# Graph attention over edges on one Trainium2 core: two tiles of K|V rows by ScalarE, turned copies by VectorE

**Trace summary.** The page is one execution under the profiler, slowest core; times in us unless marked ns, Lnnn a source line. Parts: engine busy times, 40 slices in busy tenths (PEclk is TensorE's granted clock), DMA queues, the critical chain, the costliest instruction groups (busy, mean ns, idle before and its releaser), DMA issues.

```text
span 2076.5 us, 40007 instructions
## 1 busy us (share of the span) xinstructions
PE 1534.6 (74%) x9945; PEld 1252.3 (60%) x9945; DVE 1028.8 (50%) x2285; ACT 427.8 (21%) x1154; POOL 1559.1 (75%) x1660
## 2 busy tenths in 40 slices
PE   6987777777777777778677777777766776777776
PEld 4766566656655566666566556566655655556555
DVE  6766644545545445445444444444444444444444
ACT  3332221212222212112121111111111111111111
POOL 7777777777777777777777777777777777777775
PEclk9999987877788878777877777776777777777776
DMA  8624333333333333333333333333333333333332
GB/s 187 148 75 108 104 96 90 101 90 95 95 94 95 91 93 95 93 90 95 94 95 89 88 89 93 89 87 88 94 88 89 88 93 89 88 89 94 89 89 61
DMA packets 246473, 197.23 MB, mean 95 GB/s; under 512 B 151364, under 2 KB 218520, under 8 KB 246234
## 3 DMA queue, kind: packets, MB, share of 16 engines
q0 software_dynamic: 52768, 105.55, 19.8%
q10 hardware_dynamic: 62440, 55.47, 8.9%
q1 hardware_dynamic: 131151, 35.08, 7.6%
HBM read 179.48 MB, written 16.42 MB: 94 GB/s over the span
## 4 chain that ended last, share of the span: by engine, by line
POOL 36%; PE 19%; issue 18%; ACTq 12%; DVE 7%; ACT 3%; DMA 3%; SPq 2%; POOLq 0%; DVEq 0%
POOL acc L462 27%; POOL kv L462 9%; ACTq L321 7%; ACTq L314 3%; PE wide L1117 3%; PE wide L1124 3%; PE bank_pair L1067 3%; DVE msg L891 2%; PE bank_pair L1008 2%; PE bank_pair L1102 2%; DMA out<-out_win 2%; PE wide L1125 1%; PE wide L1119 1%; ACT onehotT L579 1%; ACTq L290 1%
## 5 line engine op out<-in xcount | busy, mean ns | idle before, releaser
L462 POOL DMA_INDIRECT acc<-kv_table,idx_slot x1185 | 1118.4, 944 | 361.2 <-issue 357.6
L462 POOL DMA_INDIRECT kv<-kv_table,idx_slot x384 | 362.3, 943 | 117.1 <-issue 116.5
L1117 PE MATMUL wide<-msg,onehot 128*64 128x64 f32 x1664 | 167.8, 255 | 352.2 <-DVE msg L891 336.2
L1117 PEld LDWEIGHTS wide<-msg,onehot 128*64 128x64 f32 x1664 | 136.8, 163 | 395.2 <-issue 334.5
L1067 PE MATMUL bank_pair<-w_edge,attrT 128*128 128x128 f32 x1664 | 322.9, 354 | 0.0
L1067 PEld LDWEIGHTS bank_pair<-w_edge,attrT 128*128 128x128 f32 x1664 | 274.2, 250 | 65.6 <-issue 65.6
L911 DVE TENSOR_TENSOR out_win<-wide,x_win 128x64 f32<-128x64 f32 x208 | 46.7, 225 | 493.8 <-ACT carry L591 231.8
L1102 PE MATMUL bank_pair<-q_win,onehotT 128*128 128x128 f32 x1664 | 291.0, 334 | 0.0
L1102 PEld LDWEIGHTS bank_pair<-q_win,onehotT 128*128 128x128 f32 x1664 | 275.6, 250 | 0.0
L1064 PE MATMUL bank_pair<-b,ones 3*128 3x512 bf16 x208 | 99.1, 476 | 159.9 <-ACT attrT L571 153.7
L591 ACT COPY carry<-wide 64x64 f32<-64x64 f32 x416 | 85.7, 206 | 623.0 <-PE wide L1119 427.5
(11 more groups left out here) (107 smaller groups left out, 1562.0 us busy)
## 6 DMA issues: line engine op xcount, KB each, us to landing
attr<-in_edge_attr ACTq DMA_DIRECT2D x207, 256.0 KB
acc<-kv_table ACTq DMA_DIRECT2D x1536, 0.5 KB
acc<-kv_table,idx_slot POOLq DMA_INDIRECT x1185
q_win<-q_table SPq DMA_DIRECT2D x416, 16.0 KB
x_win<-in_x SPq DMA_DIRECT2D x416, 16.0 KB
out<-out_win SPq DMA_DIRECT2D x416, 16.0 KB
kv<-kv_table,idx_slot POOLq DMA_INDIRECT x384
kv_table<-kvq_out SPq DMA_DIRECT2D x10, 560.0 KB
```

Source lines behind the costliest of these rows:

```text
L462: pool.indirect_dma_start(kv[k][:, t, :], None, kv_table, bass.IndirectOffsetOnAxis(idx_slot[k][:, t:t + 1], 0)).then_inc(kv_gathered[k], 16)
L1117: last = nc.tensor.matmul(win_ps[lower, :], onehot[k % HOT][:, g, 0, :], msg[k % 2][:, g, 0, :], start=g == 0, stop=first and g == G - 1)
```

**Timings so far.**

| | |
|---|---|
| time, median of 3 runs | 2078.12 us |
| profiled execution: time, span | 2078.35 us, 2076.5 us |
| GpSimd (POOL) busy | 1559.1 us, 75% of the span |
| TensorE matmuls (PE) busy | 1534.6 us, 74% |
| VectorE (DVE) busy | 1028.8 us, 50% |
| ScalarE (ACT) busy | 427.8 us, 21% |
| single rows fetched by ScalarE | 1536 DMAs of 0.5 KB |
| indirect DMAs of GpSimd from the K\|V table | 1569 |

**Task.**

```python
h = jnp.maximum(_layernorm(x, axis=-1), 0.0)
Qh, Kh, Vh = h @ WQ + bQ, h @ WK + bK, h @ WV + bV      # 8 heads of 8
Eh = edge_attr @ WE + bE
score = Kh[src] * Qh[dst] * inv_sqrt_d * Eh
score = jnp.exp(jnp.clip(score.sum(-1, keepdims=True), -5.0, 5.0))
msg = Vh[src] * score
out = x + jax.ops.segment_sum(msg, dst, num_segments=n)
```

**Modification.** ScalarE now fetches two tiles in each round, the last tile of slots 11 and 4, so that GpSimd leaves both out. It reads sixteen row numbers in each of the 16 supers and issues sixteen row DMAs, six before the exponential, four between it and the copies of the carry, six behind these; the first tile is fetched in supers 0 to 7, the second in supers 8 to 15 for the next round. The copies of the turned features and one-hots go from ScalarE to VectorE, between the shift matrices of a super and the messages of the super before. The next attribute load stays on ScalarE. (Old helper functions, which the kernel above shows, are cut from the diff.)

```diff
--- before.py
+++ after.py
@@ -73,9 +73,9 @@
 NWINDOW = -(-N // WINDOW)
 UNROLL = 16
 HOT = 4
-ROW_SLOT, ROW_TILE = 14, TILES - 1
-ROWS = 10
-ROW_TURNS = -(-P // ROWS)
+ROW_SLOTS, ROW_TILE = [11, 4], TILES - 1
+ROW_TURNS = UNROLL // len(ROW_SLOTS)
+ROWS = P // ROW_TURNS
 NITER = NSUPER // UNROLL
 STORE_LAG = 4
 assert GP * GQ == NGROUP and NITER * UNROLL == NSUPER and 0 < REPEATED < P
@@ -171,7 +171,7 @@
         SLOT = TILES * 2 * F
         SLOT_AT = {12: 0, 13: SLOT, 14: RW, 15: RW + SLOT, 4: 2 * RW, 5: 2 * RW + SLOT, 6: 3 * RW, 7: 3 * RW + SLOT,
                    8: 4 * RW, 9: 4 * RW + SLOT, 10: 5 * RW, 11: 5 * RW + SLOT}
-        row_idx = sb("row_idx", [1, P], I32)
+        row_idx = [sb(f"row_idx{n}", [1, P], I32) for n in range(len(ROW_SLOTS))]
         idx_slot = [sb(f"idx_slot{k}", [P, TILES], U32) for k in range(UNROLL)]
         kv = [sb(f"kv{k}", [P, TILES, 2 * F]) for k in range(4)]
         kv += [acc[:, SLOT_AT[k]:SLOT_AT[k] + SLOT].rearrange("p (t f) -> p t f", t=TILES) for k in range(4, UNROLL)]
@@ -226,7 +226,7 @@
 
         attr_loaded, q_loaded = sems("attr_loaded", 2), sems("q_loaded", 2)
         gather_begun, kv_gathered = sem("gather_begun"), sems("kv_gathered", UNROLL)
-        row_idx_loaded, rows_fetched, fetch_begun = sem("row_idx_loaded"), sem("rows_fetched"), sem("fetch_begun")
+        row_idx_loaded, rows_fetched, fetch_begun = sems("row_idx_loaded", len(ROW_SLOTS)), sems("rows_fetched", len(ROW_SLOTS)), sem("fetch_begun")
         idx_staged, onehot_built, ke_done, keq_done = (sem(n) for n in ("idx_staged", "onehot_built", "ke_done", "keq_done"))
         logits_done, clip_done, weight_done, msg_done, added = (sem(n) for n in ("logits_done", "clip_done", "weight_done", "msg_done", "added"))
         attrT_done, attrT_copied, onehotT_done, onehotT_copied = (sem(n) for n in ("attrT_done", "attrT_copied", "onehotT_done", "onehotT_copied"))
@@ -297,28 +297,7 @@
                           edge_attr[E - GROUP:E, :].rearrange("(p g) f -> p (g f)", g=G)).then_inc(attr_loaded[s], 16)
 
         def looped_tiles(k):
-            return [t for t in range(TILES) if k != ROW_SLOT or t != ROW_TILE]
-
...
         block = ctx.enter_context(nc.Block())
 
@@ -564,19 +543,9 @@
             for s in range(2):
                 load_attr(act, s * SUPER, s)
 
-            def turned(sup, k, slot_used, ahead=True, last=False):
...
+            def load_next_attr(sup, k):
                 act.wait_ge(attrT_done, sup + 1)
-                if slot_used:
-                    act.wait_ge(e_done, sup - 1)
-                nc.scalar.copy(attrT[k % 2][:], attrT_ps).then_inc(attrT_copied, 1)
-                if last:
-                    load_last_attr(act, k % 2)
-                elif ahead:
-                    load_attr(act, (sup + 2) * SUPER, k % 2)
-                act.wait_ge(onehotT_done, sup + 1)
-                if slot_used:
-                    act.wait_ge(qe_done, sup - 1)
-                nc.scalar.copy(onehotT[k % 2][:], onehotT_ps).then_inc(onehotT_copied, 1)
+                load_attr(act, (sup + 2) * SUPER, k % 2)
 
             def weights(sup, first):
                 act.wait_ge(clip_done, sup + 1)
@@ -590,37 +559,72 @@
                     rows = slice(half * WINDOW, (half + 1) * WINDOW)
                     nc.scalar.copy(carry[rows, :], win_ps[rows, :]).then_inc(carried, 1)
 
-            ROW_PARTS = [(0, 3), (3, 6), (6, ROWS)]
+            def load_row_idx(sup, n):
+                rows = src[bass.ds(sup * SUPER + GROUP, GROUP)].rearrange("(o p g) -> o p g", o=1, g=G)[:, :, G - 1]
+                with nc.allow_non_contiguous_dma("the sources of one tile"):
+                    act.dma_start(row_idx[n][:], rows).then_inc(row_idx_loaded[n], 16)
+
+            def load_next_row_idx(i, k):
+                if k == 0:
+                    load_row_idx(UNROLL * (i + 1) + ROW_SLOTS[1], 1)
+                if k == ROW_TURNS:
+                    load_row_idx(UNROLL * (i + 1) + ROW_SLOTS[0], 0)
+
+            def row_numbers(i, k, first, final):
+                n, part = k // ROW_TURNS, k % ROW_TURNS
+                if n == 0 and not first:
+                    sup, loads = UNROLL * i + ROW_SLOTS[0], i
+                elif n == 1 and not final:
+                    sup, loads = UNROLL * (i + 1) + ROW_SLOTS[1], i + 1
+                else:
+                    return []
+                if part == 0:
+                    act.wait_ge(row_idx_loaded[n], 16 * loads)
+                    act.sem_inc(fetch_begun, 1)
+                    act.wait_ge(msg_done, sup - UNROLL + 1)
+                    act.sem_inc(fetch_begun, 1)
+                return nc.values_load_multi_w_load_instructions(
+                    row_idx[n][:, part * ROWS:(part + 1) * ROWS], engines=(mybir.EngineType.Activation,), min_val=0, max_val=N - 1,
+                    skip_runtime_bounds_check_because="src holds row numbers of x")[1]
+
+            def fetch_rows(k, nodes, part_of):
+                n, row = k // ROW_TURNS, k % ROW_TURNS * ROWS
+                for r in range(*part_of) if nodes else []:
+                    act.dma_start(kv[ROW_SLOTS[n]][row + r:row + r + 1, ROW_TILE, :], kv_table[bass.ds(nodes[r], 1), :]
+                                  ).then_inc(rows_fetched[n], 16)
+
+            ROW_PARTS = [(0, 6), (6, 10), (10, ROWS)]
+
+            def finish(sup, i, k, first, final):
+                nodes = row_numbers(i, k, first, final)
+                fetch_rows(k, nodes, ROW_PARTS[0])
+                if not (first and k == 0):
+                    weights(sup - 1, first and k == 1)
+                fetch_rows(k, nodes, ROW_PARTS[1])
+                if not (first and k == 0):
+                    carry_on(sup - 1)
+                fetch_rows(k, nodes, ROW_PARTS[2])
 
             with act.If(any_outside(act) < 1):
                 for s in range(2):
                     act.wait_ge(kv_stored[s], 32 * (NCHUNK // 2))
-                load_row_idx(act, UNROLL + ROW_SLOT)
                 for k in range(UNROLL):
-                    turned(k, k, k >= 2)
-                    if k > 0:
-                        weights(k - 1, k == 1)
-                        carry_on(k - 1)
+                    load_next_attr(k, k)
+                    load_next_row_idx(0, k)
+                    finish(k, 0, k, True, False)
                 with act.Fori(1, NITER - 1) as i:
                     for k in range(UNROLL):
-                        turned(UNROLL * i + k, k, True)
-                        nodes = row_numbers(act, mybir.EngineType.Activation, i, k) if k < ROW_TURNS else []
-                        fetch_rows(act, k, nodes, ROW_PARTS[0])
-                        weights(UNROLL * i + k - 1, False)
-                        fetch_rows(act, k, nodes, ROW_PARTS[1])
-                        carry_on(UNROLL * i + k - 1)
-                        fetch_rows(act, k, nodes, ROW_PARTS[2])
-                        if k == ROW_TURNS:
-                            load_row_idx(act, UNROLL * (i + 1) + ROW_SLOT)
+                        load_next_attr(UNROLL * i + k, k)
+                        load_next_row_idx(i, k)
+                        finish(UNROLL * i + k, i, k, False, False)
                 for k in range(UNROLL):
                     sup = NSUPER - UNROLL + k
-                    turned(sup, k, True, k < UNROLL - 2, k == UNROLL - 3)
-                    nodes = row_numbers(act, mybir.EngineType.Activation, NITER - 1, k) if k < ROW_TURNS else []
-                    fetch_rows(act, k, nodes, ROW_PARTS[0])
-                    weights(sup - 1, False)
-                    fetch_rows(act, k, nodes, ROW_PARTS[1])
-                    carry_on(sup - 1)
-                    fetch_rows(act, k, nodes, ROW_PARTS[2])
+                    if k < UNROLL - 3:
+                        load_next_attr(sup, k)
+                    elif k == UNROLL - 3:
+                        act.wait_ge(attrT_done, sup + 1)
+                        load_last_attr(act, k % 2)
+                    finish(sup, NITER - 1, k, False, True)
                 weights(NSUPER - 1, False)
                 carry_on(NSUPER - 1)
             with act.Else():
@@ -863,9 +867,9 @@
 
                 if rounds is None:
                     wait_kept(dve, NCHUNK + k + 1)
-                elif fetches is not None and k == ROW_SLOT:
-                    dve.wait_ge(kv_gathered[k], 16 * (TILES - 1) * fetches + 16 * TILES)
-                    dve.wait_ge(rows_fetched, 16 * P * fetches)
+                elif fetches is not None and k in ROW_SLOTS:
+                    dve.wait_ge(kv_gathered[k], 16 * (TILES - 1) * fetches + (16 * TILES if k >= EARLY else 0))
+                    dve.wait_ge(rows_fetched[ROW_SLOTS.index(k)], 16 * P * fetches)
                 else:
                     dve.wait_ge(kv_gathered[k], 16 * (TILES * rounds - missing))
                 if not missing:
@@ -910,6 +914,16 @@
                     dve.wait_ge(win_stored[1], 16 * (sup - 1))
```

(15 more changed lines are left out.)

**Effect.** The edit cost 16.9% of the run time.

The changed kernel takes 2431.32 us (median of 4 runs, 2418.32 to 2438.04), 1.1691 times the time before [1.1673, 1.1709]; the increase is 353 us. Its profiled execution took 2418.32 us.

The account below looks back on a forecast made before the run. GpSimd was taken as the bound before, ScalarE's chain after: 9.1 + 1.95 + 1.0 - 0.85 = 11.2 us per super, so 192 x (11.2 - 9.9) = 250 us more, 2320 us, range 2150 to 2430 us.

Parts of the forecast that it names:

- The bound before and the worth of the gathers: GpSimd bounds the edge loop before; twelve gathers fewer at 1.248 us each would save 15 us if ScalarE keeps up.
- The time of a super after: On ScalarE's chain, a super with fetches takes about 11.2 us, and all sixteen of a round have them.
- 9.1 us, the mean of two: Starting time of a super with fetches before, from two lying 8.71 and 9.49 us apart by their sums' starts.
- five more DMAs on the chain and six more reads: Added to ScalarE's chain in each super: 5 x 0.39 = 1.95 us for row DMAs, about 1.0 us for reads.
- The price of 0.2 us per read: Ten reads between the one-hot copy's end and the next row DMA take up to 1.95 us, 0.2 us each.
- Taking the copies off ScalarE: The copies, 0.58 us each, leave ScalarE; about 0.85 us of the two stands on its chain and is subtracted per super.
- The pace before: Base of the sum over 192 supers: 9.9 us per super, from a round of 127 gathers lasting 158.5 us.

**Why the direction was right and terms of the sum were not.**

**The main cause.** The time rose because ScalarE issues sixteen row DMAs and reads sixteen row numbers in each of 192 supers, and most of this stands between the copy of the carry and the exponential for which VectorE and TensorE wait. A row DMA with its address holds ScalarE's queue for 0.39 us and the sixteen reads for 1.27 us; the super's time went from 9.35 to 11.12 us, and 192 x 1.77 = 340 us is the whole difference of the two profiled spans. With the row DMAs left out, which took the reads out of the trace as well, the kernel took 2065.61 us. With three of the DMAs moved behind the exponential, and nothing else changed, it took 2274.35 us instead of 2431.32, at a lower granted clock of TensorE (a mean of 0.57 against 0.64 between 400 and 1900 us). How the time divides between DMAs and reads is known from their durations alone.

The Trainium skill, Perfetto Trace Analysis, section "DMA Instruction — HWDGE (DVE, Sync)", says that the issuing sequencer is free for its next instruction only when the descriptors have been generated. The traces agree: the row DMAs of ScalarE stand 0.39 us apart, and between two of them ScalarE begins nothing but two short instructions for the address, 0.04 and 0.03 us.

**The bound before and the worth of the gathers: right.** The prediction took GpSimd as the bound and 15 us for twelve gathers of 1.248 us. Without row DMAs and reads the changed kernel was 15.7 us faster than the one before.

**The time of a super after: right in sum, by luck.** The prediction put 11.2 us; the pace was 11.12 us. Three terms behind the 11.2 us were off, and they cancel. The numbers below are means over ordinary supers, with fetches and away from the loop's return (k from 1 to 11), of rounds 1 to 5. Such a super took 9.38 us before, where the prediction started from 9.1 us, the mean of two. For five more DMAs on the chain and six more reads it added 2.95 us. With two tiles fetched and the copies left on ScalarE the super took 10.96 us, 1.58 us more. The stretches that hold the DMAs grew by 2.0 us, close to the 1.95 us of the forecast. The stretch from the issue of the attribute DMA to the first row DMA behind it, which holds the reads, did not grow by 1.0 us but became shorter: 2.07 us for sixteen reads, 2.50 us for ten before.

The price of 0.2 us per read came from one super (six reads at that price make 1.2 us, where the sum took 1.0). All reads of the kernel before (ns: least, median, most):

```profile
L314 ACTq TENSOR_LOAD <-row_idx x156: 729/1192/2537, 254.9 to 2027.8; - x156
```

Ten reads took 1.2 us in supers with even k and 2.4 us in supers with odd k, in every round, and the prediction had read a super of the second kind. There the reads begin beside the one-hot copy, so the 1.95 us behind that copy is not their whole time either. In the changed kernel sixteen reads took 1.06 to 1.48 us, 0.08 us each. What doubles the time of every other ten stays open.

The third miss goes the other way. Taking the copies off ScalarE was to give back 0.85 us per super. It gave 0.1 us on ScalarE's chain and cost 0.2 us in the stretch that holds TensorE's sums, so the super went from 10.96 to 11.13 us. The kernel with two tiles and ScalarE's copies took 2379.39 us (one run), 52 us less than the median with the copies on VectorE. A copy does not hold ScalarE's queue: the next DMA was issued 0.17 us after a copy of 0.59 us had begun. The Trainium skill, Perfetto Trace Analysis, section "DVE / Act Engine Instruction (TENSOR_ADD, Activation, etc)", says that the sequencer pushes such an instruction into a wait queue and goes on to the next one, and this trace agrees.

**The pace before: the step that failed.** The sum took 192 x (11.2 - 9.9), with the 9.9 us that a round of 127 gathers allows as the time of a super. The supers took 9.35 us in the mean: 8.8 us until 1100 us, while gathered slots and ten supers without gathers from the table gave them a lead, and 9.9 us only after that. The missing 192 x 0.55 = 106 us are nearly all of the distance between the 2320 us predicted and the 2431 us measured, which lies 1.3 us above the range. The supers' own pace, not the one that the gathers allow, was what a slower chain had to be compared with.

**A part that the sum did not have.** At each of the ten returns of ScalarE's loop a super took about 15 us instead of 11; one such return shows 3.04 us (1184.38 to 1187.43) in which ScalarE issues nothing. The kernel before had a stop like it, 2.3 us, right behind three supers without fetches that took some 7 us and could absorb it. The ten returns make 10 x 4 = 40 us, or 0.2 us of the pace of 11.12 us; the last four supers of a round, 10.3 to 11.0 us in the mean, made up for it.

**What stays open.** Why TensorE's granted clock was lower with the copies on VectorE (0.64 against 0.69), and with it the sums longer, was not tried. It is not the main cause: the kernel with three DMAs moved ran at 0.57 and took 157 us less. No run kept the reads and left out the DMAs.

**What to carry to other kernels.**

An engine's busy share says nothing about its queue: here ScalarE was 8% busy and its DMA issues and register reads held 46% of the chain. Count issues and register reads as work of the engine in program order, and look at which of them stand ahead of an instruction that others wait for; copies queued beside them may cost next to nothing. An edit that takes one thing out can take out more, and the trace shows it: here the reads were gone with the DMAs that used them. And when a change moves the bound from one engine to another, take the base of the sum from the measured pace of the whole stretch, since a producer that starts ahead lets its consumer run faster than the steady rate for a long time.

**What was not expected of the hardware.**

Sixteen register reads in a row took 1.2 to 1.3 us in most supers, 0.08 us each, and a single one 0.46 us; ten in a row took 1.2 us in every other super of the kernel before and 2.4 us in the ones between. Using one register for all sixteen addresses brought consecutive row DMAs from 0.39 to 0.32 us. A copy of 128x512 values from PSUM took 585 ns on ScalarE and 692 ns on VectorE.
